# Mamba mixer on one core: the four softplus tiles of a chunk in one visit to the table, and the pieces of a chunk placed anew

### Which function is being tuned?

```python
xf = x.reshape(B, C, -1).transpose(0, 2, 1)          # 2 x 4096 tokens x 512
xz = layernorm(xf) @ in_proj_w.T                     # 2 x 1024 channels
xin, z = jnp.split(xz, 2, axis=-1)
xs = silu(causal_conv4(xin) + conv_b)
x_dbl = xs @ x_proj_w.T                              # dt (32), B (16), C (16)
delta = softplus(dt @ dt_proj_w.T + dt_proj_b)
# scan over tokens, for each channel and each of 16 states:
#   h = exp(delta * A) * h + (delta * xs) * B ;  y = sum over states of h * C
y = (y + xs * D_skip) * silu(z)
out = x + y @ out_proj_w.T
```

### What does the change do?

`soft` makes all four `delta` tiles of the next chunk at unit 25, with one load of the softplus table and one load of the table of exponentials behind it; before, it made two tiles at unit 25 and two at unit 31, with such a pair of loads each time. TensorE makes the four `dt_pair` results in a row at unit 23, and the ring's order is changed to match. Other pieces move: `turn_back(k, 0)` from unit 23 to 24, `square1` to unit 29, `take_c` to unit 26, `scale1` on VectorE from unit 29 to 31, `scale2` from 1 to 2, `affine` from 3 to 1, one piece of the last projection from unit 30 to 31, and the taps and the products on GpSimd by a unit or more. The prologue is changed in the same way. The diff, cut to its core:

```diff
@@ -67,12 +67,12 @@
 TB_GROUP = (TB0, TB1, TB2, TB3)
 
 RING = ((TB2, -1), (XIN0, 1), (TB3, -1), (XIN1, 1), (OUT01, -1), (XIN2, 1), (XIN3, 1), (OUT23, -1), (Z01, 1),
-        (MEAN1, 2), (Z23, 1), (X_PROJ, 1), (MEAN2, -1), (DT0, 1), (DT1, 1), (TB0, 0), (TURN_C, 1), (TB1, 0),
-        (Z45, 1), (VAR1, 2), (DT2, 1), (DT3, 1), (Z67, 1), (VAR2, -1))
+        (MEAN1, 2), (Z23, 1), (X_PROJ, 1), (MEAN2, -1), (DT0, 1), (DT1, 1), (DT2, 1), (DT3, 1), (TB0, 0),
+        (TURN_C, 1), (TB1, 0), (Z45, 1), (VAR1, 2), (Z67, 1), (VAR2, -1))
 RING_FIRST = ((0, MEAN1), (0, VAR1), (0, XIN0), (0, XIN1), (0, XIN2), (0, XIN3), (0, Z01), (1, MEAN1), (0, Z23),
...
                         if prepare:
                             add_tap(k + 1, 0, 2)
                     elif unit == 12:
-                        if late:
-                            sum_tokens(k - 2)
+                        if prepare:
+                            add_tap(k + 1, 1, 0)
                     elif unit == 13:
                         if prepare:
-                            add_tap(k + 1, 1, 0)
+                            add_tap(k + 1, 1, 1)
                     elif unit == 14:
                         if prepare:
-                            add_tap(k + 1, 1, 1)
+                            add_tap(k + 1, 1, 2)
                     elif unit == 15:
                         if prepare:
-                            add_tap(k + 1, 1, 2)
+                            add_tap(k + 1, 2, 0)
                     elif unit == 16:
-                        if prepare:
-                            add_tap(k + 1, 2, 0)
-                    elif unit == 17:
                         if prepare:
                             add_tap(k + 1, 2, 1)
                     elif unit == 18:
...
@@ -466,16 +467,21 @@
                         if prepare:
                             add_tap(k + 1, 3, 1)
                             add_tap(k + 1, 3, 2)
-                    elif unit == 24:
-                        if normalize:
-                            keep_tail(k + 2)
                     elif unit == 25:
                         if prepare and not first_of_image(k + 1):
                             first_decay(k + 1, 0)
-                    elif unit == 29:
+                    elif unit == 26:
                         if prepare:
                             make_du(k + 1, 0)
+                    elif unit == 27:
+                        if prepare:
                             make_carry(k + 1, 0)
+                    elif unit == 30:
+                        if prepare and not first_of_image(k + 1):
+                            first_decay(k + 1, 1)
+                    elif unit == 31:
+                        if normalize:
+                            keep_tail(k + 2)
 
         @block.tensor
         def _(pe):
...
@@ -802,6 +818,9 @@
                         if prepare:
                             dt_pair(k + 1, 0)
                             dt_pair(k + 1, 1)
+                            dt_pair(k + 1, 2)
+                            dt_pair(k + 1, 3)
+                    elif unit == 24:
                         if scans:
                             turn_back(k, 0)
                         if prepare:
@@ -809,29 +828,28 @@
                     elif unit == 25:
                         if scans:
                             turn_back(k, 1)
+                        if prepare:
+                            in_tile(k + 1, 12, 0)
                     elif unit == 26:
                         if prepare:
-                            in_tile(k + 1, 12, 0)
                             in_tile(k + 1, 12, 1)
+                    elif unit == 27:
+                        if prepare:
                             in_tile(k + 1, 13, 0)
-                    elif unit == 27:
-                        if prepare:
                             in_tile(k + 1, 13, 1)
+                    elif unit == 28:
                         if normalize:
                             token_mean(k + 2, VAR1, sq)
-                    elif unit == 28:
-                        if prepare:
-                            dt_pair(k + 1, 2)
                     elif unit == 29:
                         if prepare:
-                            dt_pair(k + 1, 3)
                             in_tile(k + 1, 14, 0)
                             in_tile(k + 1, 14, 1)
                     elif unit == 30:
                         if prepare:
                             in_tile(k + 1, 15, 0)
+                    elif unit == 31:
+                        if prepare:
                             in_tile(k + 1, 15, 1)
-                    elif unit == 31:
                         if finish:
                             token_mean(k - 1, VAR2, sq2)
 
...
@@ -940,12 +958,12 @@
                 act.activation(c_tok[:, c % 2], src[:, 0:TS * XR].rearrange("p (s r) -> p s r", s=TS)
                                [:, :, C_ROW:C_ROW + STATES], ACT.Copy).then_inc(was_read(c, TURN_C)[0], 1)
 
-            def soft(c, half):
+            def soft(c):
 
                 act.preload_act_table_set("softplus")
                 ge(act, da_ready, (c - 1) * UNITS)
                 ge(act, du_ready, (c - 1) * 2)
-                for q in (2 * half, 2 * half + 1):
+                for q in range(4):
                     j = DT_GROUP[q]
                     act.wait_ge(ring_mm, made(c, j))
                     act.activation(delta[:, c % 2, 2 * q:2 * q + 2, :].rearrange("p a t -> p (a t)"),
...
@@ -1105,107 +1121,103 @@
                         if finish:
                             first_y(k - 1, 1, 2)
                     elif unit == 1:
+                        if scans and not first_of_image(k):
+                            first_exps(k, 1)
                         if scans:
                             take_z(k, 3)
+                        if prepare:
+                            affine(k + 1)
                     elif unit == 2:
                         if late:
                             rstd2(k - 2)
                         if scans:
                             first_y(k, 0, 0)
-                    elif unit == 3:
-                        if prepare:
-                            affine(k + 1)
-                    elif unit == 4:
-                        if scans and not first_of_image(k):
-                            first_exps(k, 1)
                     elif unit == 5:
                         if prepare:
                             take_xin(k + 1, 0)
+                    elif unit == 6:
+                        if prepare:
+                            make_tap(k + 1, 0, 0)
...
                             silu_u(k + 1)
                     elif unit == 23:
                         if prepare:
                             take_z(k + 1, 1)
+                    elif unit == 24:
+                        if prepare:
+                            take_xd(k + 1)
+                    elif unit == 25:
+                        if prepare:
+                            soft(k + 1)
+                    elif unit == 26:
+                        if prepare and not first_of_image(k + 1):
+                            first_exps(k + 1, 0)
+                        if finish:
+                            square2(k - 1)
+                        if prepare:
+                            take_c(k + 1)
+                    elif unit == 29:
                         if normalize:
                             square1(k + 2)
-                    elif unit == 24:
-                        if prepare:
-                            take_xd(k + 1)
-                    elif unit == 25:
-                        if prepare:
-                            soft(k + 1, 0)
-                            take_c(k + 1)
-                    elif unit == 26:
-                        if finish:
-                            square2(k - 1)
-                    elif unit == 27:
-                        if prepare and not first_of_image(k + 1):
-                            first_exps(k + 1, 0)
-                    elif unit == 29:
                         if scans:
                             first_y(k, 1, 1)
-                        if prepare:
-                            take_z(k + 1, 2)
                     elif unit == 30:
                         if normalize:
                             rstd1(k + 2)
-                    elif unit == 31:
-                        if prepare:
-                            soft(k + 1, 1)
+                        if prepare:
+                            take_z(k + 1, 2)
 
         @block.vector
         def _(dve):
...
@@ -1304,7 +1316,7 @@
                             add_y(k, unit - LAG)
                     if finish and unit < LAG:
                         add_y(k - 1, UNITS - LAG + unit)
-                    if unit == 1:
+                    if unit == 2:
                         if late:
                             scale2(k - 2)
                     elif unit == 4:
```

(137 more changed lines are left out.)

57 lines of the change are left out of this document (28 added, 29 removed).

### What does the profiler show before the change?

One profiled execution on the slowest core, in us unless ns is written; L12 is line 12 of the kernel. 1 busy time (PEld: TensorE's weight loads), 2 busy tenths in 40 slices (PEclk: granted clock), 3 DMA queues, 4 the chain that ended last, 5 costly groups with the idle time before them and its releaser, 6 DMA issues. The chain is left out here.

```text
span 5125.6 us, 73809 instructions
## 1 busy us (share of the span) xinstructions
PE 4743.5 (93%) x25011; PEld 3928.1 (77%) x25011; DVE 3896.7 (76%) x3682; ACT 3578.0 (70%) x7283; POOL 3394.4 (66%) x3845
## 2 busy tenths in 40 slices
PE   7899999999999999999999999998699999999999
PEld 5777777777777777777777777777588888888887
DVE  4999999999999999999999999999732222222221
ACT  7888888988888898888889888988422222222222
POOL 6999999999999999999999999999410000000000
PEclk8999999999999999999999999999799999999999
DMA  2111111111112111111211111111220101010110
GB/s 95 50 55 56 62 60 55 56 57 56 54 59 65 54 54 59 55 56 58 62 55 56 54 59 55 56 63 50 85 74 25 50 25 50 25 50 25 40 35 17
DMA packets 139310, 272.50 MB, mean 53 GB/s; under 512 B 12561, under 2 KB 46225, under 8 KB 138546
## 3 DMA queue, kind: packets, MB, share of 16 engines
q1 hardware_dynamic: 138936, 267.77, 16.3%
HBM read 216.86 MB, written 50.86 MB: 52 GB/s over the span
## 5 line engine op out<-in xcount | busy, mean ns | idle before, releaser
L361 POOL TENSOR_TENSOR dbh<-du,b_rep 128x1020 f32<-128x1020 f32 x1024 | 2415.2, 2359 | 63.0 <-PE h_tok L548 54.2
L1238 DVE TENSOR_TENSOR_SCAN dbh<-da,dbh 128x1024 f32<-128x1024 f32 x1024 | 2319.3, 2277 | 15.2 <-POOL dbh L364 7.8
L967 ACT ACTIVATE da<-delta,neg_a 128x255 f32<-128x255 f32 x4096 | 1702.8, 468 | 264.3 <-DVE dbh L1238 261.1
L548 PE MATMUL h_tok<-ident,dbh 128*128 128x128 f32 x8192 | 1170.7, 283 | 298.3 <-DVE y_t L1249 275.1
L548 PEld LDWEIGHTS h_tok<-ident,dbh 128*128 128x128 f32 x8192 | 941.9, 144 | 570.6 <-DVE dbh L1238 401.0
L1249 DVE SCALAR_TENSOR_TENSOR y_t<-h_tok,c_tok,y_t 128x512 f32<-128x512 f32 x1664 | 1151.7, 733 | 31.2 <-PE h_tok L548 31.1
L511 PE MATMUL ring<-xn,w_big 128*128 128x256 f32 x4096 | 1031.6, 396 | 8.1 <-ACT xn L869 4.4
L1598 DVE SCALAR_TENSOR_TENSOR g_lo<-g,wf,g_hi 128x512 fp32r<-128x512 f32 x256 | 194.3, 759 | 1068.4 <-ACT g_hi L1559 1068.4
L1555 ACT ACTIVATE g<-h_ps,early 128x512 f32<-128x512 f32 x256 | 176.3, 688 | 1014.4 <-PE h_ps L1503 1014.4
L511 PEld LDWEIGHTS ring<-xn,w_big 128*128 128x128 f32 x4096 | 785.0, 200 | 125.1 <-ACT delta L951 16.0
L325 POOL TENSOR_TENSOR cv<-cv,taps 128x512 f32<-128x512 f32 x384 | 491.3, 1280 | 51.1 <-ACT taps L897 38.9
(11 more groups left out here) (124 smaller groups left out, 5177.4 us busy)
## 6 DMA issues: line engine op xcount, KB each, us to landing
b_rep<-b_scr SPq DMA_DIRECT2D x512, 256.0 KB, 3.2
x_t<-in_x SPq DMA_DIRECT2D x32, 512.0 KB, 4.6
x<-in_x SPq DMA_DIRECT2D x32, 512.0 KB, 4.6
x_scr<-x SPq DMA_DIRECT2D x32, 512.0 KB, 4.2
tn_scr<-d SPq DMA_DIRECT2D x32, 512.0 KB, 4.3
tn<-tn_scr SPq DMA_DIRECT2D x32, 512.0 KB, 6.7
x2t<-x_scr SPq DMA_DIRECT2D x32, 512.0 KB, 5.4
out<-x2t SPq DMA_DIRECT2D x16, 1024.0 KB, 5.1
```

Source lines behind the costliest of these rows:

```text
L361: pool.tensor_tensor(slot[:, :, 1:T], du[:, half, :, 1:T], rep, ALU.mult)
L548: mm = pe.transpose(h_tok[:, ts, d * P:d * P + P], dbh[:, unit % HS, d, ts * P:ts * P + P], ident[:, :])
L967: last = act.activation(da[:, unit % DS, d, 1:T], delta[:, k % 2, HT * half + d, 1:T], ACT.Exp, scale=neg_a[:, HT * half + d, n:n + 1])
L1238: dve.tensor_tensor_scan(h, da[:, unit % DS].rearrange("p a t -> p (a t)"), h, 0.0, ALU.mult, ALU.add).then_inc(h_ready, 1)
```

### How long did it take before?

| What | Before |
|---|---|
| time, median of 3 runs | 5122.34 us (5118.88 to 5123.94) |
| the profiled execution: time, span | 5127.43 us, 5125.6 us |
| TensorE busy in the span | 4743.5 us (93%) |
| VectorE busy | 3896.7 us (76%) |
| ScalarE busy | 3578.0 us (70%) |
| GpSimd busy | 3394.4 us (66%) |
| VectorE busy between 2200 and 3400 us, within the mixer | 1189.64 of 1200.00 us |
| GpSimd, TensorE, ScalarE busy in the same stretch | 1128.75, 1102.05, 1070.73 us |

### What was predicted before the run?

The prediction took VectorE to bound the mixer. Some 24 us from the wait before its sums and 2 us from prologue loads made 26 us, from 5122 to 5096 us, with a range from 5080 to 5124 us.

### Faster or slower?

The edit cost 1.2% of the run time.

| | before | changed |
|---|---|---|
| median | 5122.34 us (5118.88 to 5124.85, 5 runs) | 5181.51 us (5174.56 to 5188.02, 5 runs) |
| ratio | | 1.0119, 95% interval 1.0105 to 1.0133 |
| span of the profiled execution | 5125.6 us | 5186.2 us |
| ScalarE busy | 3578.0 us | 3501.1 us |
| VectorE busy | 3896.7 us | 3902.1 us |

The account below looks back on a forecast made before the run.

Parts of the forecast that it names:

- VectorE is the bound, ScalarE's loads are not the gain: In the mixer VectorE sets the time; removing 82 us of ScalarE's table loads is not itself the gain.
- Most of the wait before the sums goes: At a chunk's end, most of VectorE's 31 us wait for the last transpose goes: some 24 us won.
- The gate's slack of 3 us is just used up: At unit 25, two more dt pairs and a transposition use up `turn_back`'s lead of about 3 us; no wait allowed.
- The loads of the prologue, 2 us: In the prologue, the table loads saved win 2 us.
- The way to the other side: Gate waits about 1 us in each of 32 chunks, sums wait as before: 5154 us; slower had chance 0.12.

### Why was the prediction wrong?

**The main cause.** The change puts four dt pairs (the matmuls that feed the softplus) in a row right ahead of the work that VectorE's gate product waits for. These matmuls use 33 of TensorE's rows. Behind them the granted clock was 0.50, the lower of its two levels, for some 6 us in half of the chunks and some 3 us in most others; in such a stretch eight transpositions took 1.97 us in place of 1.07, and `turn_back`, which makes the gate's operand, came up to 2.9 us late. VectorE, which sets the time of the mixer, waited 63.6 us before its gate products, 2.2 us in the kernel before; in the three chunks in which the clock stayed up, it did not wait there. With the dt pairs filled up to 96 rows by rows of zeros, and nothing else, the clock stayed at 1.00 there, this wait was 6.3 us, and the changed kernel took 5127.05 us, the same as the kernel before beside it (ratio 0.9998). The kernel before gains from the same filling, so the clock does not account for the whole difference between the two kernels; the parts are added up below.

The Trainium skill, page "TensorE: Matmul & The Clock Gate", section "What's actually happening", gives the two levels as 1.2 and 2.4 GHz; the trace agrees on their ratio, with 0.50 and 1.00 and durations nearly doubled.

**VectorE is the bound, ScalarE's loads are not the gain: right.** ScalarE was busy 77 us less, near the 82 us worked out from the loads, and the time rose.

**Most of the wait before the sums goes: right in size, but not for the reason given.** At a chunk's end VectorE waited for the last transposition before its sums, and some 24 us of this wait were forecast to go; it went from 31.2 to 8.0 us. The prediction put the wait down to the pieces that stood ahead of that transposition, and to its buffer `h_tok`, freed late. At the full clock neither costs much: with 96 rows in its dt pairs and nothing moved, the kernel before had 3.1 us of this wait left and took 5095.21 us. It was a slow stretch: around the second two dt pairs of a chunk the clock fell to 0.50, and projection matmuls behind them took 3.78 us for eight records, where twelve had taken 2.76 us earlier in the chunk. To move these dt pairs away did take the wait away, so that the size came out was in part luck.

**The gate's slack of 3 us is just used up: this step failed.** In the kernel before, `turn_back` was done 3 us before the gate needed it. The prediction set two more dt pairs and a transposition against this slack, about 3 us, and allowed nothing for a wait. That is what they take at the full clock (1.99 and 1.07 us in the kernel before), and at that clock the sum was right: with the dt pairs over 96 rows the gate waited 6.3 us in the whole kernel. But four pairs over 33 rows brought a slow stretch with them, the transposition and `turn_back` ran in it, and the gate waited 63.6 us. The kernel before showed such a stretch already, around its second two dt pairs; the sum holds only for the first two.

**The loads of the prologue, 2 us: missed.** The prediction counted 2 us for the table loads saved ahead of the first scan. That scan began at 89.81 us, before at 88.94 us; nothing was won.

**The way to the other side: right in kind, not in its terms.** As the strongest way to lose, the prediction had the gate wait 1 us a chunk, with the waits before the sums unchanged, and 5154 us. The gate waited 2 us a chunk (63.6 / 32), and the sums did not wait as before.

**Left out: GpSimd.** The change moves GpSimd's first convolution tap for the next chunk from unit 8 to 7. There GpSimd stood over 3 us a chunk for ScalarE (125.5 us in all, 38.9 before) and then came late with the terms that the scans need; VectorE's wait for it rose from 7.8 to 22.6 us. With the dt pairs at 96 rows, this one tap put at unit 9 took the changed kernel from 5127.05 to 5100.7 us.

**How the parts add up.** With the dt pairs over 33 rows as they were, the single visit and the four dt pairs in a row alone, every other piece in its old place, took 5181.17 us, 1.0099 of the kernel before (1.0084 to 1.0114), and the whole change 1.0119: in sum the pieces placed anew neither caused the loss nor cured it. With the clock up they took the wait before the sums from 26.8 to 4.0 us, and the early tap cost as much again. With the dt pairs over 96 rows the kernel before took 5095.2, the single visit alone 5118.0, the whole change 5127.1, and the change with the first tap at unit 9 5100.7 us. Of the 59 us about 32 thus remain with the clock up behind the dt pairs, most of it from the tap. The other 27 or so are the slow stretch, which costs some 62 us where it now lies (the difference of the ratios 1.0119 and 0.9998) and cost some 34 where it lay (5128.91 - 5095.21). TensorE's mean granted clock is 0.973 and 0.972: it was not slow for longer, but where VectorE waits for it.

**What stays open.** No run tells how many rows would do, or why with 33 rows the clock stayed up in 14 of 31 chunks with the single visit alone, and in 3 of 31 with the whole change. The changed kernel with the later tap was not run with 33 rows.

### What carries over to other kernels?

Before a piece is moved on TensorE, read the granted clock stretch by stretch: durations taken where it was 1.00 did not hold here behind matmuls over 33 rows, and the slow stretch moved with them, from a place where it cost 34 us to one where it cost 62. Filling narrow matmuls up with rows of zeros can be worth more than a new order of the work; here it was worth 0.66% on the kernel before, by an edit of three lines. And an engine that is ahead loses its lead where it is made to wait for a piece too early: with the dt pairs at 96 rows, putting GpSimd's first tap two units later won 26 us.

### What was not expected of the hardware?

The granted clock fell to 0.50 while TensorE's records were busy without a gap (2.00 of 2.00 us in each of the two stretches from 2094 to 2098 us of the changed kernel, in which the four dt pairs ran). It followed the number of rows of the dt pairs: over 33 rows it was down in them or behind them in 28 of 31 chunks of the changed kernel; over 96 rows no fall began there in any chunk.

With 96 rows it still fell elsewhere, among matmuls over 128 rows, as from about 977 us, where TensorE had been busy only 1.50, 1.22 and 1.43 of 2.00 us in the stretches from 972 to 978 us; VectorE did not wait there (2.00 of 2.00 us).

Here the rows cost no time by themselves. Four dt pairs in a row with the clock up took 3.89 us over 33 rows (the kernel before with the single visit alone) and 3.81 us over 96 (the changed kernel with its dt pairs filled up):

```profile
2087.18 3.89 PE L538 MATMUL ring<-xd,w_dt 33*128 33x256 f32 x16
```

```profile
2063.02 3.81 PE L544 MATMUL ring<-xd,w_dt 96*128 96x256 f32 x16
```

The Trainium skill, page "TensorE: Matmul & The Clock Gate", section "Why this matters for your kernels", has a matmul over 32 rows take the same time as one over 128; these two numbers agree with it.
